# A graph propagation kernel: each batch's degrees and products split into two phases, S kept once, five ring slots

### What is the reference?

```python
# B=8, N=2048, C=64, R=16, all float32; w_scale = 1
def gnn(x, W, U, w_scale):
    Ws = 0.5 * (W + swapaxes(W, -1, -2))
    A = sigmoid(U @ U.T)                      # the same for all batches
    K = Ws * A[None]
    deg = maximum(K.sum(-1), 1e-12)
    d = rsqrt(deg)
    K = K * d[:, :, None] * d[:, None, :]
    return w_scale * einsum('bnm,bmc->bnc', K, x)
out = layernorm(x + gnn(x, adj, U, w_scale), axis=-1)
```

### What does the change do?

In each batch the units come in a new order, and the first seven hold all that block rows 0 and 2 need: their row sums are complete after unit 6 and their column sums after unit 2 (columns 0 and 2 come from (0,0), (2,2), (0,2) alone). So the degrees are made in two phases, 0 for block rows 0 and 2, 1 for 1 and 3. Phase 0 of batch b (column sums c0, turning d0, root e0, half of x scaled) is done within step b, and the first turns and products of batch b (items T and G) follow in that same step; the others come in the next one. Phase 1 (c1, d1, e1) is done at the start of the next step. The last batch takes the same groups of products as the others. S is kept once: a unit is written again when the batch before has used it. The ring gets a fifth slot, `back` has six slots instead of four, the column sums are copied to a buffer of their own and read from PSUM by ScalarE, and the store of batch B-2 moves from ScalarE's queue to SyncE's. The sizes of the turns, the products and the elementwise operations on S are unchanged.

```diff
-UNITS = [(2, 2), (1, 1), (3, 3), (0, 1), (2, 3), (0, 2), (1, 3), (0, 3), (1, 2), (0, 0)]
-DOUBLED = {(1, 1), (2, 2), (3, 3)}
+UNITS = [(0, 0), (2, 2), (0, 2), (0, 1), (2, 1), (0, 3), (2, 3), (1, 1), (3, 3), (1, 3)]
+PHASE_UNITS = 7
...
-STAGES = [[([(0, 1), (2, 3)], []), ([], [(0, 1), (2, 3)])], both((0, 2)), both((1, 3)), both((0, 3)), both((1, 2)),
-          both((0, 0), (2, 2)), both((1, 1), (3, 3))]
...
-W_SLOTS = 4
+PHASES = [[both((0, 2)), both((0, 0), (2, 2)), [([(0, 1), (0, 3)], [])], [([(2, 1), (2, 3)], [])]],
+          [[([], [(0, 1), (2, 1)])], [([], [(0, 3), (2, 3)])], both((1, 1), (3, 3)), both((1, 3))]]
+
+W_SLOTS = 5
...
-BACK_SLOTS = 4
+BACK_SLOTS = 6
...
-Y_AFTER = 2
+Y_AFTER = 4
...
+DEGREES_AT, SCALE_AT = (15, 2), (16, 3)
...
     "first": """
-        m0 m1 m2 m3 m4 m5 m6 m7 m8 m9 m10 m11 m12 m13 m14 m15 m16 m17 m18 m19 a0 a1 s0 s1""",
+        m0 m1 m2 m3 m4 m5 m6 m7 m8 m9 m10 m11 m12 m13 m14 m15 m16 m17 c0 d0 T0 e0 r14 T1 r15 r16 G0 G1 m18 m19
+        T2 r17 G2 G3""",
...
     "middle": """
-        m2 t0 y0 t1 g0 m3 t2 m4 g1 m5 g2 m6 t3 g3 g4 m7 t4 g5 g6 m8 t5 g7 g8 g9 m9 t6 g10 g11 t7 m10 g12 g13 t8
-        m11 g14 g15 m12 t9 g16 g17 m13 t10 g18 m14 t11 g19 g20 m15 t12 g21 m16 g22 g23 m17 t13 g24 g25 m18 t14
-        g26 m19 t15 g27 g28 g29 a0 g30 s0 a1 g31 s1""",
...
+        m0 R0 t3 g2 g3 m1 g4 g5 g6 c1 g7 d1 r0 g8 m2 t8 r1 r2 e1 m3 g9 g10 m4 t9 r3 g11 g12 g13 y0 t10 r4 g14
+        g15 m5 m6 t11 r5 g16 g18 g20 m7 t12 r6 g22 m8 t13 r7 g24 m9 t14 x0 g26 m10 c0 r8 g28 d0 r9 m11 t15 v0
+        r10 t16 k0 r11 m12 g30 m13 t17 r12 g32 g33 m14 t18 r13 g34 m15 g35 t19 r14 e0 g36 m16 m17 T0 r15 k1 g37
+        g38 g39 T1 r16 m18 G0 m19 T2 r17 G1""",
     "end": """
-        t0 t1 s0 t2 s1 t3 t4 y0 g0 g1 g2 g3 t5 t6 t7 g4 g5 g6 g7 g8 g9 t8 t9 t10 g10 g11 g12 g13 g14 g15 t11 t14 t15
-        g16 g17 g18 g19 g20 g21 g22 g23 h0 t16 t17 g24 g25 g26 g27 g28 g29 g30 g31 g32 g33 g34 g35""",
+        t3 R0 g2 g3 t8 t9 g4 g5 c1 g6 g7 d1 e1 t10 t11 y0 g8 g9 t12 g10 g11 t13 g12 g13 t14 g14 g15 t15 g16 g18
+        t16 x0 g20 g22 t17 g24 g26 t18 v0 g28 t19 g30 k0 g32 g33 g34 g35 h0 g36 g37 g38 g39""",
...
             def times_a(b, parity, c):
...
-                if k == 0:
-
-
-                    read = b - (2 if (I, J) in DOUBLED else 1)
-                    if due(count := read * NB + UNIT_DONE[I, J]):
-                        dve.wait_ge(s_turned, count)
-                        dve.wait_ge(naturals_used, read * NC + NATURAL_DONE[I, J])
+                if k == 0 and due(b):
+
+                    dve.wait_ge(s_turned, (b - 1) * NB + UNIT_DONE[I, J])
+                    dve.wait_ge(naturals_used, (b - 1) * NC + NATURAL_DONE[I, J])
...
-                        if m == 2 and has(b, 1):
-                            scale_x(p, 1 - parity, 0)
+                        if m == SCALE_AT[1] and has(b, 1):
                             scale_x(p, 1 - parity, 1)
                             scale_d(p, 1 - parity)
+                        if m == SCALE_AT[0]:
+                            scale_x(b, parity, 0)
                         times_a(b, parity, 2 * m)
                         times_a(b, parity, 2 * m + 1)
-                        if m == 0 and has(b, 1):
-                            sum_rows(p)
-                        if m == 1 and has(b, 1):
-                            degrees(p)
+                        if m == DEGREES_AT[1] and has(b, 1):
+                            degrees(p, 1)
+                        if m == DEGREES_AT[0]:
+                            degrees(b, 0)
```

More of the change, by code:

```diff
@@ L84, in places @@
 def places():
-    a_at, s_at, at, end = {}, {}, 0, 0
+    at_column, at = {}, 0
     for u, I, J, k, _, width in CHUNKS:
-        a_at[I, J, k] = at
+        at_column[I, J, k] = at
         at += width
[L90 to L99, removed]
+    return at_column, at
+AT, COLS = places()
 def loads():
@@ L140, with cols_after @@
 FRESH = [J for J, (I, _) in FIRST_UNIT.items() if I == J and J > 0]
-assert FRESH == [1, 2, 3]
-NCOL = 1 + sum(not (I == J and k == KB - 1) and not (k == 0 and FIRST_UNIT[J] == (I, J))
-               for _, I, J, k, _, _ in CHUNKS) + sum(I == J for J, (I, _) in FIRST_UNIT.items())
+assert FRESH == [2]
+def cols_after(chunks):
+    count = 1
+    for _, I, J, k, _, width in CHUNKS[:chunks]:
+        first = FIRST_UNIT[J] == (I, J)
+        if I == J and width == P or k == 0 and first and J:
+            continue
+        count += 2 if k == 1 and first and J and I == J else 1
+    return count
+NCOL = cols_after(NC)
+PHASE_COLS = [cols_after(KB * 3), NCOL]
+assert all(J % 2 for _, J in UNITS[3:7] + UNITS[7:])
 def stage_groups(stage):
@@ L168, in stage_groups, with groups @@
     return merged
[L171 to L192, removed]
+def groups(phases):
+    out, n, ends, phase_groups, phase_tiles = [], 0, {}, [], []
+    for stages in phases:
+        for stage in stages:
+            for natural, back in stage_groups(stage):
+                tiles = []
+                for pieces in back:
+                    at, placed = 0, []
+                    for I, J, k, blocks in pieces:
+                        placed.append((I, J, k, blocks, at))
+                        ends[I, J] = n + 1
+                        at += P * blocks
+                    tiles.append((n, placed))
+                    n += 1
+                out.append((natural, tiles))
+        phase_groups.append(len(out))
+        phase_tiles.append(n)
+    return out, n, ends, phase_groups, phase_tiles
+GROUPS, NB, UNIT_DONE, PHASE_GROUPS, PHASE_TILES = groups(PHASES)
 NATURALS = [chunk for natural, _ in GROUPS for chunk in natural]
@@ L196, with first_bank_done @@
 assert len(NATURALS) == NC
[L198 to L204, removed]
+PHASE_NATURALS = [sum(len(natural) for natural, _ in GROUPS[:end]) for end in PHASE_GROUPS]
+UNIT_AT = {unit: u for u, unit in enumerate(UNITS)}
+def first_bank_done():
+    return max(n for _, tiles in GROUPS for n, placed in tiles if any(piece[0] % 2 == 0 for piece in placed)) + 1
+EVEN_DONE = first_bank_done()
+assert all(J % 2 for natural, _ in GROUPS[PHASE_GROUPS[0]:] for _, J, _ in natural)
 assert NB % BACK_BANKS == 0
@@ L525, in has @@
         def has(b, lag):
-            return not isinstance(b, int) or 0 <= b - lag < B
+            return 0 <= b - lag < B
         def order_name(b):
-            return ("first" if not has(b, 1) else "second" if not has(b, 2) else "end" if not has(b, 0) else
-                    "last" if not has(b, -1) else "middle")
+            return "first" if not has(b, 1) else "end" if not has(b, 0) else "second" if not has(b, 2) else "middle"
         @block.sync
@@ new lines, in scale_x @@
+            def scale_x(p, parity, phase):
+                dve.wait_ge(d_ready, 2 * p + phase + 1)
+                if phase == 0:
+                    dve.wait_ge(x_landed[parity], x_count(p, parity))
+                    if due(p):
+                        dve.wait_ge(naturals_used, (p - 1) * NC + PHASE_NATURALS[0])
+                elif due(p):
+                    dve.wait_ge(back_used, p * NB)
+                dve.tensor_tensor(half_rows(x_scaled[:, :, :], phase), half_rows(x_in[parity][:, :, :], phase),
+                                  half(d, phase).rearrange("p l (k o) -> p l k o", o=1).broadcast_to([P, 2, KB, C]), ALU.mult)\
@@ L752, in end_copy @@
             def end_copy(g):
-                last = END_GROUPS[g][1][-1][0]
+                last = GROUPS[g][1][-1][0]
                 dve.wait_ge(s_turned, (B - 1) * NB + last + 1)
-                for n, _ in END_GROUPS[g][1]:
+                for n, _ in GROUPS[g][1]:
                     place, tile = end_piece(n)
@@ L972, in step @@
                     return
-                if not has(b, 0):
-                    end_step(p, 1 - parity)
-                    return
+                rows = 0
                 if not has(b, 1):
                     logistics()
-                if has(b, 2):
-                    copy_y(q, 0, EVEN_DONE)
-                    copy_y(q, 1, NB)
-                if has(b, 1):
-                    root_degrees(p)
-                order, rows = tensor_order(order_name(b)), 0
-                for i, (kind, item) in enumerate(order):
-                    if kind == "t":
+                    rows = NC - ROWS_LAG
@@ new lines, in step @@
+                for kind, item in tensor_order(order_name(b)):
+                    if kind == "R":
+                        for c in range(NC - TAIL_ROWS, NC):
+                            sum_row(p, c)
+                    if kind == "r":
+                        for c in range(rows, 2 * item + 2):
+                            sum_row(b, c)
+                        rows = max(rows, 2 * item + 2)
+                    if kind == "c":
+                        copy_column_sums(b if item == 0 else p, item)
+                    if kind == "d":
+                        read_column_sums(b if item == 0 else p, item)
+                    if kind == "e":
```

(80 more changed lines are left out.)

311 lines of the change are left out of this document (141 added, 170 removed).

### Where does the old version spend its time?

The page is one execution under the profiler, slowest core; times in us unless marked ns, Lnnn a source line. Parts: engine busy times, 40 slices in busy tenths (PEclk is TensorE's granted clock), DMA queues, the critical chain, the costliest instruction groups (busy, mean ns, idle before and its releaser), DMA issues.

```text
span 506.1 us, 14916 instructions
## 1 busy us (share of the span) xinstructions
PE 450.1 (89%) x5680; PEld 240.4 (48%) x5680; DVE 409.3 (81%) x772; ACT 344.4 (68%) x965; POOL 338.0 (67%) x323
## 2 busy tenths in 40 slices
PE   4788589999999998999899998989899898999992
PEld 2444334455445454555455544545454544555540
DVE  4699769689998899788989799879999798975433
ACT  3488848777678668677768767865877767885321
POOL 0378826785778857985878757884789667882100
PEclk9999999999999999999999999999999999999997
DMA  8889979999699987999799979998899979950020
GB/s 260 288 319 387 318 271 265 384 351 333 201 346 339 385 256 223 387 364 337 226 376 365 361 236 319 344 387 266 232 377 376 317 247 293 365 166 3 1 63 21
DMA packets 104983, 143.71 MB, mean 284 GB/s; under 512 B 39376, under 2 KB 39376, under 8 KB 104912
## 3 DMA queue, kind: packets, MB, share of 16 engines
q1 hardware_dynamic: 101120, 141.84, 82.1%
q10 hardware_dynamic: 3792, 0.92, 0.8%
HBM read 138.54 MB, written 4.19 MB: 282 GB/s over the span
## 4 chain that ended last, share of the span: by engine, by line
PE 30%; DMA 15%; ACT 3%; DVE 2%; issue 2%; SPq 1%; ACTq 0%; DVEq 0%
PE y L1141 14%; DMA w_ring<-in_adj_dram 11%; PE y L1155 6%; PE mirror L1060 5%; DMA out_dram<-res 4%; PE turned L1114 4%; SPq L566 1%; PE mirror L1133 1%; ACT back L903 1%; ACT summed_row L877 1%; ACT y_t L909 1%; DVE x_scaled L720 0%; PE turned L1133 0%; DVE s_store L692 0%; DVE mirror L676 0%
## 5 line engine op out<-in xcount | busy, mean ns | idle before, releaser
L645 POOL TENSOR_TENSOR colacc<-colacc,s_store 128x512 f32<-128x512 f32 (+2 forms) x232 | 265.4, 1144 | 57.0 <-DVE s_store L692 28.3
L676 DVE TENSOR_TENSOR mirror<-mirror,w_ring 128x512 f32<-128x512 f32 (+1 forms) x320 | 180.9, 611 | 43.7 <-DMA w_ring<-in_adj_dram 21.8
L1141 PE MATMUL y<-s_store,x_scaled 128*64 128x512 f32 (+3 forms) x640 | 200.1, 545 | 4.1 <-DVE x_scaled L720 4.0
L692 DVE TENSOR_TENSOR s_store<-mirror,a_store 128x512 f32<-128x512 f32 (+1 forms) x320 | 179.2, 602 | 14.4 <-PE y L1141 13.0
L903 ACT ACTIVATE back<-turned 128x512 f32<-128x512 f32 x210 | 116.8, 595 | 89.1 <-PE turned L1114 51.5
L877 ACT ACTIVATE summed_row<-s_store 128x512 uint8<-128x512 f32 (+1 forms) x320 | 177.0, 565 | 0.0
L1155 PE MATMUL y<-back,x_scaled 128*64 128x512 f32 (+3 forms) x504 | 161.6, 532 | 0.0
L1060 PEld LDWEIGHTS mirror<-ident,w_ring 64*128 64x128 f32 x2176 | 89.5, 149 | 122.5 <-issue 66.4
L1060 PE MATMUL mirror<-ident,w_ring 64*128 64x64 f32 x2176 | 113.5, 242 | 18.7 <-DMA w_ring<-in_adj_dram 11.2
L1114 PE MATMUL turned<-ident,s_store 64*128 64x64 f32 x1680 | 73.3, 226 | 12.4 <-ACT back L903 12.4
L1141 PEld LDWEIGHTS y<-s_store,x_scaled 128*64 128x64 f32 x640 | 53.8, 137 | 61.2 <-issue 47.6
(11 more groups left out here) (73 smaller groups left out, 212.3 us busy)
## 6 DMA issues: line engine op xcount, KB each, us to landing
w_ring<-in_adj_dram SPq DMA_DIRECT2D x256, 512.0 KB, 7.3
x_in<-in_x_dram SPq DMA_DIRECT2D x8, 512.0 KB, 7.2
out_dram<-res SPq DMA_DIRECT2D x6, 512.0 KB, 7.3
out_dram<-res ACTq DMA_DIRECT2D x1, 512.0 KB, 3.9
out_dram<-w_ring ACTq DMA_DIRECT2D x3, 128.0 KB, 2.6
res<-in_L_gnn_U_dram SPq DMA_DIRECT2D x1, 128.0 KB, 4.0
out_dram<-w_ring SPq DMA_DIRECT2D x1, 128.0 KB, 2.3
w_col<-in_L_gnn_w_scale_dram ACTq DMA_DIRECT2D x1, 0.5 KB, 3.4
```

The lines of the kernel that those rows point to most:

```text
L645: pool.tensor_tensor(acc, acc, chunk, ALU.add).then_inc(cols_added, 1)
L676: dve.tensor_tensor(chunk, chunk, row_halves(w_blocks(m, k, col0 // P, KB)), ALU.add).then_inc(summed, 1)
L692: dve.tensor_tensor(row_halves(s_store[:, at:at + width]), mirrored_chunk(parity, c), row_halves(a_store[:, a0:a0 + width]), ALU.mult).the ...
L1141: pe.matmul(y[lane(J), J % 2, P * block0:SB], x_scaled[:, KB * I + k, :], s_store[:, at:at + SB - P * block0], start=first[J] == ("natural ...
```

### How long did it take before?

| | before |
|---|---|
| time, median of 3 runs | 511.06 us (510.42 to 517.71) |
| the profiled execution | 507.88 us, its span 506.1 us |
| PE busy | 450.1 us, 89% of the span |
| DVE busy | 409.3 us, 81% |
| ACT busy | 344.4 us, 68% |
| POOL busy | 338.0 us, 67% |
| DMA | 143.71 MB, mean 284 GB/s over the span |
| chain that ended last | PE 30%, DMA 15%, ACT 3%, DVE 2%, issue 2% of the span |

### What happened to the run time?

Slower: a run takes 2.8% more time than it did.

| | before | after |
|---|---|---|
| time, median | 512.10 us of 4 runs | 523.94 us of 4 runs (522.76 to 526.36) |
| ratio after/before | | 1.0275, 95% interval 1.0214 to 1.0335 |
| the profiled execution | 507.88 us, span 506.1 us | 524.39 us, span 522.6 us |
| PE busy | 450.1 us | 459.3 us |
| DVE busy | 409.3 us | 416.5 us |

The change made the kernel 2.75% slower. The ratio is that of the fast runs alone, and so a little above that of the two medians (1.023). The profiled execution before, 507.88 us, is quicker than the median before, while the one after lies at its median: the two traces differ by 16.5 us, the medians by 11.8 us.

What follows compares the result with a forecast made beforehand. TensorE was taken to set the pace (52.2 us of a 56 us batch), so only waits and the placing of work could gain: 511 - 8 (end) - 5 (fifth slot) + 1 (S held once) = 499 us, 487 to 512 in 8 of 10 cases.

Steps and rivals of the forecast that it cites:

- 8 us at the end: End of the run: the covered 4.8 us chain plus 1.7 us of products and some 1.5 us of turns moved ahead.
- In the end step TensorE waits 4.8 us for the degrees and the scaled x: End step, 456.54 to 461.38 us: products of phase 0 cover this wait once half of x is scaled a step earlier.
- Three groups of turns and four products move ahead of the end step; the first step takes them, where TensorE has 16 us idle: Last batch: 1.7 us of products and some 1.5 us of turns pass step by step into the first step's idle time.
- The fifth slot takes 0.7 us a batch of waits, 5 us: Steady steps: the fifth slot takes some waits for W and `back`, 0.7 us a batch, 5 us over seven.
- S held once costs 1 us over the run: VectorE waits to write (0,0) for the previous batch's products, and gets a second degree chain; 1 us lost over the run.
- The way to be slower that the prediction named: VectorE loses 3 us a batch at the start, 1.5 us at phase 0's degrees; steps 58.5 us, about 520 us; slower: 0.16.

### Why was the prediction wrong?

The prediction was 499 us (487 to 512), faster; measured were 523.94 us against 512.10 us, slower by 2.75% (2.14 to 3.35%). The gain that the forecast rested on, 8 us at the end, wasn't there to be had: the end step had under 1 us of TensorE's idle time, and the 7 us of work that left it came back in full in the first two batches, which took 7.6 us longer. The loss comes from the steady step, which grew from 55.9 to 57.6 us, 10 us over six batches, mainly by the order in which TensorE makes it. (These figures are from one trace of each kernel; they add up to 16.5 us, of which the medians show 11.8 us.)

**"In the end step TensorE waits 4.8 us for the degrees and the scaled x": wrong, and this carried the forecast.** The chain of waits did lead through those 4.8 us, but TensorE was busy for 4.05 of 4.90 us with turns that it had to make anyway. From the last turned pair to the last product it stood idle for 0.9 us before and 1.3 us after. There was less than 1 us to win.

**"Three groups of turns and four products move ahead of the end step; the first step takes them, where TensorE has 16 us idle": half right.** The end did become shorter, by 6.8 us from the last turned pair to the last product, with 7.15 us less of TensorE's work. The forecast had 3.2 us of work there and the rest as waits; it was all work. But the 16 us of the first stretch aren't free: 5.6 us of them pass before TensorE's first transposes, and the rest are small waits (the longest 2.3 us). TensorE also runs there at about half its later rate: after the change products of 512 columns follow one another every 0.85 us up to 67 us and every 0.43 us later. (The clock column of the profile has 1.00 for this stretch, but its records only begin at 68.2 us, where the rate doubles.) Its busy time up to the end of batch 1 grew by 6.8 us. With all of the first batch's early products put behind its last pair, batch 0 ended 10.4 us earlier and batch 1 took 12.9 us longer (526.28 us in all): such work costs its time wherever it stands. TensorE was 89% busy before and 88% after, so a change that leaves its work as it is can only win by idle time, and a steady step had 3.7 us of it.

**"The fifth slot takes 0.7 us a batch of waits, 5 us": the mechanism was right, the sum wasn't.** Taken out again, the slot costs 21 us (545.30 us). Yet no gain over the kernel before is to be seen, which ran its steps in 55.9 us on four slots: with the change the loads come late, and the slot repairs that.

**"S held once costs 1 us over the run": the steady steps lost 10 us, and not by the wait that was named.** VectorE does wait 4.2 us a step for the products of unit (0,0). But without any such wait, with turns and products reading A in place of S, the kernel still took 522.17 us and the first four pairs of turned blocks their 12.7 us. The price lies in TensorE's order. The products of the old batch stand before the pairs of the new one, and so TensorE alone paces pairs 0 to 3 (12.80 of 12.80 us busy) and 14 to 19, while VectorE, idle for 4.3 us at first, then paces pairs 4 to 13 (17.33 of 18.60 us, then 11.53 of 11.60 us), and the loads stand close behind (385 GB/s in pairs 10 to 13). With the wait away and pairs 1 to 4 turned earlier nothing was won (524.45 us). With pairs 5 to 9 also spread evenly among the products, the step fell to 56.5 us and the kernel to 518.19 us, 5.8 us less than after the change.

So the order costs some 1.1 of the 1.7 us a step. How much of that order S held once forces is open: it forces pair 2 to stand behind products of (0,0), but by the table of orders not where pairs 5 to 9 stand, and no run spread these with S kept once. Some 0.6 us a step are open too, and part of them may be that the one trace before was a quick one. VectorE's work, which grew from 49.4 to 50.4 us a step with the second chain of degrees, is a candidate: with 2.4 us of VectorE's reductions taken out of a step, the two steps at full clock fell from 57.2 and 57.5 us to 55.2 us each, though the whole kernel only to 521.87 us. Six slots for `back` instead of four and ScalarE's copies of the column sums were not tried alone.

The Trainium skill's page "Perfetto Trace Analysis" (section Optimization Strategy) says that where the most-contended engine changes over time, interleaving those regimes may help. The trace agrees: the change cut an even step into regimes and lost 1.7 us a step, and interleaving its front again, in a kernel without the waits for the old batch's products, gave back 1.1 us.

**The way to be slower that the prediction named** was nearly this one in time (520 us, steps of 58.5 us), by VectorE's stall at the start and at the second degrees. The steps did grow, to 57.6 us, but with VectorE's stalls for the old batch taken away the kernel still took 522.17 us, so that the time came out near is luck.

**The half clock is a companion.** After the stretches in which TensorE stood waiting, the granted clock fell from 2.4 to 1.2 GHz for 3.4 or 6.8 us at a time, 20.5 us between 160 and 455 us. (In the stretches of some 10.5 us before these falls TensorE was busy for 7.1 to 7.9 us.) This agrees with the Trainium skill's page "TensorE: Matmul & The Clock Gate" (section "HAM oscillation — how this bites in real kernels"), which tells of bursts that start at the low clock after a wait. With needless turns put into the idle time the clock stayed at its full level from 69 to 509 us, and the kernel took 523.35 us: practically the same.

Last, the finish, which the forecast left out. After the last product it took 14.2 us instead of 10.2 us. ScalarE began to copy the first half of y 5.3 us before the last product was through (15.2 us before the change), and it copies the second half only when it has done the layer norm and the stores of the first, at 512.20 us, 3.8 us after the last product. These 4.0 us are read from the traces; no run undid them.

### What carries over to other kernels?

A chain of waits shows what released whom, not what can be saved: ask for the busy time of the pacing engine in the same window before you count a link as a gain (here 4.05 of 4.90 us were busy). Work moved forward through a pipeline of steps doesn't vanish, it arrives in the first step, and what it costs there has to be looked up. When two engines are both nearly full in a step (here TensorE 52.2 and VectorE 49.4 of 55.9 us), judge an order by stretches: where each is full in turn while the other waits, the step is longer than the busy time of either, however much idle time the mean shows.

### What did the runs show of the hardware?

- TensorE runs at a lower rate in the first stretch: in the kernel after the change x16 transposes take 1.1 us up to 67 us and 0.5 to 0.7 us later.
- 20.5 us at half clock cost hardly anything here (57.6 us a step with them, 57.3 us without); in one of the four pieces VectorE was busy for 6.50 of 6.50 us and so set the pace.
- One ring slot of 1 MB was worth 21 us at a mean of 275 GB/s. The loads go at 376 to 385 GB/s in pairs 10 to 19 and at 224 GB/s in pairs 4 to 9 (batch 6 after the change); that the slot's worth comes from evening this out is likely, and was not tested.
